# A decoder kernel on one core: the context load of the second layer is issued one step earlier, behind the weight load

## The chip, the core and the metric

The kernel runs on one core of a Trainium2 chip. The core has four computing engines, each with its own instruction stream that it executes in order: PE (matrix products; PEld is its loading of weights), DVE (vector), ACT (activation functions), POOL; and SP, which here does nothing but issue DMA transfers. Engines wait for one another at semaphores: a wait holds up everything behind it on the same engine. The metric is the time of one execution on the device in microseconds (us), lower is better.

## The reference

A small decoder of two layers on 64 sequences ("batches") of 128 tokens and 256 features, in float32. Each of its six blocks adds to the residual stream x:

```
x = x + ssm(layernorm(x))                        # layer 0: a state-space block
x = x + cross_attention(layernorm(x), ctx)       # 16 heads
x = x + recurrence(layernorm(x))                 # 64 sequential steps, one for each batch
x = x + attention(rms_norm(layernorm(x)))        # layer 1: 16 heads, 4 of keys and values
x = x + cross_attention(layernorm(x), ctx)       # one head; q = x Wq, k = ctx Wk, v = ctx Wv
x = x + experts(layernorm(x))                    # 8 experts, 2 for each token, and a shared one
```

The recurrence runs over the 64 batches as its time, so its last state is known only when all of layer 0 is done; its output is h = tanh(x Wo + c_final Uo + b).

## The kernel before

The residual stream stays in on-chip memory (x_res). The program is a row of phases with a barrier between them: "start", "layer0", "layer1", "route", "experts". The change lies in the phase "layer1". It handles one batch at a time and pipelines the batches: every engine runs a list of steps, and in step i it does a piece of batch i, another of batch i-1, and so on. The helper `pipeline(eng, lag, step)` (L162) unrolls the first lag+1 steps, loops over the rest up to 64, and unrolls lag more to drain. The order within a step is written out by hand for every engine, and only semaphores tie the engines' steps together.

For each batch, SP issues three loads in this phase, into one buffer each:

- `load_output(b)`, L1542 (128 KB): the part of the recurrence's output that was stored in DRAM in layer 0. It waits for s_u, the signal that DVE's `s_head` (L1828) has read the buffer for the batch before. `s_head` waits for this load; in DVE's step, it stands second.
- `load_weights(b)`, L1546 (60 KB): the b-th of 64 pieces of the experts' weights. It waits for w2_lo, DVE's `weights_low` (L1894) of the piece before; ACT's `weights_high` (L1801) reads it first.
- `load_context(b)`, L1551 (128 KB): the context of the second cross-attention. It waits for d_vmm, the signal that PE's `d_project` (L1602 to L1610; L197, then L191) has read the buffer for the batch before. `d_project` of the same batch reads it.

The lines that the text speaks of, in their order around a step: DVE's `s_head` L1828; DVE's low halves L1816, which PE's `s_out` (L177 to L179, 128x256) and `s_project` (128x384) need; PE's `s_transpose` L1576; PE's scores L627, DVE's row maxima L634, ACT's exponents L644, PE's turning of them L663, and their copies L670 on ACT and L675 on DVE; DVE's rotary products L1846 and L1852; ACT's `s_values` L1720; PE's turning of q and k L1587 and ACT's copies L1726 and L1728; PE's `d_project`, L197 (q and k) and L191 (v). d_vmm comes with the last instruction of L191.

Engines don't run the same step number at the same time. DVE's step i runs beside PE's step i-1: `s_head(i-1)` is near the start of DVE's step i, and `d_project(i-4)` near the end of PE's step i-1.

Of the kernel before, what the change touches and what calls it, by code (L numbers as in the profile page):

```python
# [124 lines left out]
def decoder(nc, args, xo_dram, cum_dram, table, out):  # L125
# [4 lines left out]
    with ExitStack() as stack:  # L130
# [19 lines left out]
        def past(count):  # L150

            return not isinstance(count, int) or count > 0

        def live(b):

            return not isinstance(b, int) or 0 <= b < NB

        def tile(dram, b):

            return dram[b] if isinstance(b, int) else dram[ds(b, 1)].rearrange("o t d -> t (o d)")  # L160

        def pipeline(eng, lag, step, once={}, tail=None):  # L162

            for i in range(lag + 1):
                step(i)
                if i in once:
                    once[i]()
            with eng.Fori(lag + 1, NB) as i:
                step(i)
            for i in range(NB, NB + lag):  # L170
                step(i)
                if tail:
                    tail(i)
# [189 lines left out]
        with phase("start") as block:  # L363
            @block.sync
            def _(e):
                e.dma_start(w_dt[:, :, :], dt_in).then_inc(S["dt_loaded"], 16)
                e.dma_start(const[:, :], table[:, 0:C_END]).then_inc(S["const_loaded"], 16)
                e.dma_start(small[:, :], small_in).then_inc(S["small_loaded"], 16)
                e.dma_start(rows[:, :], rows_in).then_inc(S["small_loaded"], 16)
                e.wait_ge(S["x_loaded6"], 16)  # L370
                e.dma_start(w0p[:, 0:2560], plain_in[:, 0:2560]).then_inc(S["in_loaded"], 16)
                e.dma_start(staged[:, 0:1024], split_in[:, 0:1024]).then_inc(S["out_loaded"], 16)
                e.dma_start(staged[:, 1024:3072], split_in[:, 1024:3072]).then_inc(S["cross_loaded"], 16)
                e.dma_start(w0p[:, 2560:6144], plain_in[:, 2560:6144]).then_inc(S["forget_loaded"], 16)
                e.wait_ge(S["p_kept"], 1)
                e.dma_start(cum_dram.rearrange("(k c) (h t) -> (c h) k t", k=NT // P, h=NH),
                            cumT.rearrange("p (k t) -> p k t", t=P)).then_inc(S["p_stored"], 16)
# [1157 lines left out]
        with phase("layer1") as block:  # L1535
            @block.sync
            def _(e):
                e.dma_start(dbv_row, dbv).then_inc(S["l1_bias"], 16)

                def load_output(b):  # L1540
                    if past(b): e.wait_ge(S["s_u"], b)
                    e.dma_start(s_xo_, tile(xo_dram, b)).then_inc(S["s_xo"], 16)  # L1542

                def load_weights(b):
                    if past(b): e.wait_ge(S["w2_lo"], b)
                    e.dma_start(w_piece, experts_in[b] if isinstance(b, int) else experts_in[ds(b, 1)].rearrange("o p n -> p (o n)"))\  # L1546
                        .then_inc(S["w2_load"], 16)

                def load_context(b):
                    if past(b): e.wait_ge(S["d_vmm"], b)  # L1550
                    e.dma_start(d_ctx_, tile(ctx, b)).then_inc(S["d_ctx"], 16)  # L1551

                def step(i):
                    b = i
                    if live(b):
                        load_output(b)
                    b = i - 3
                    if live(b):
                        load_context(b)
                    b = i - 2  # L1560
                    if live(b):
                        load_weights(b)

                pipeline(e, 3, step)
                e.wait_ge(S["s_proj"], NB)
                e.dma_start(t_table, table[:, C_END:R_END]).then_inc(S["t_table"], 16)

# [968 lines left out]
```

## Time and profile before

| | us |
|---|---|
| median of 3 executions | 3365.52 (3363.57 to 3366.08) |
| the profiled execution | 3366.08 |
| its span, from the first to the last instruction | 3364.1 |
| PE busy in the span | 3045.8 (91%) |
| DVE busy | 2667.6 (79%) |
| ACT busy | 2253.0 (67%) |
| POOL busy | 695.8 (21%) |
| mean granted clock of PE | 0.963 |

The span's 40 slices are 84.1 us each; the phase "layer1" lies in slices 23 to 35. DMA is nowhere the bound in it: about 20 GB/s. The granted clock is given as a share of 2.4 GHz; it has two levels, 1.00 and 0.50, and a stretch with both shows a number between them. In the rows below, a number in square brackets behind an instruction is the time for which its engine stood idle ahead of it, and the name behind the arrow is what ended that.

### The profile page before, as it was taken

Reading aid. Unit: us, or ns where it says so; the run is one execution under the profiler, and the core shown is the slowest. Engines: PE = TensorE matmul, PEld = TensorE weight load, DVE = VectorE, ACT = ScalarE, POOL = GpSimd, SP = SyncE. Lnnn points to the kernel's source line nnn. Section 1 sums busy time; section 2 is a strip of 40 time slices with the busy share of each in tenths; the row PEclk is TensorE's granted clock in tenths of the full one; section 3 lists DMA queues with packets and bytes.
Section 4 is the critical chain, followed back from the end, with each engine's and each line's share of the span. In section 5 each row is a group of like instructions: output and inputs, shape, how many; then the busy total and the mean of one; then the engine's idle time right before and its main releaser. Section 6 shows DMA issues by size and latency. Waiting matters only on the chain. (4 is left out here: it accounts for less than half of the span.)

```text
span 3364.1 us, 90305 instructions
## 1 busy us (share of the span) xinstructions
PE 3045.8 (91%) x26647; PEld 2631.5 (78%) x26648; DVE 2667.6 (79%) x7670; ACT 2253.0 (67%) x8327; POOL 695.8 (21%) x874
## 2 busy tenths in 40 slices
PE   6699999999999999999997788888888889598998
PEld 4588888888888888888886677777777777487998
DVE  5688888888888888888884577777777777787776
ACT  4477777777777777777774677777777777243333
POOL 0122222222222222222221111111111111033333
PEclk8799999999999999999999899999999999699999
DMA  5111111111111111111110000000000000023443
GB/s 202 36 42 41 43 48 47 41 41 41 43 49 47 41 41 41 42 48 48 41 42 11 25 20 23 19 19 21 21 19 19 23 19 19 11 104 116 136 138 88
DMA packets 128164, 161.51 MB, mean 48 GB/s; under 512 B 35027, under 2 KB 92000, under 8 KB 126560
## 3 DMA queue, kind: packets, MB, share of 16 engines
q1 hardware_dynamic: 117456, 126.94, 12.8%
q0 software_dynamic: 10640, 33.71, 2.6%
q8 instruction: 37, 0.61, 0.1%
q14 instruction: 31, 0.25, 0.0%
HBM read 102.60 MB, written 61.53 MB: 49 GB/s over the span
## 5 line engine op out<-in xcount | busy, mean ns | idle before, releaser
L644 ACT ACTIVATE work<-bank,att 128x128 f32<-128x128 f32 x2048 | 720.3, 377 | 76.8 <-DVE att L634 71.0
L644 ACT ACTIVATION_READ_ACCUMULATOR work<-bank,att 128x1 f32 x2048 | 445.2, 217 | 0.0
L634 DVE TENSOR_REDUCE att<-bank 128x4 f32<-128x512 f32 x512 | 335.1, 686 | 127.5 <-PE bank L627 127.5
L291 POOL TENSOR_TENSOR tiny<-tiny,const 128x1 f32<-128x1 f32 x384 | 222.2, 579 | 1029.1 <-DVE tiny L309 1023.7
L1149 DVE SCALAR_TENSOR_TENSOR work<-work,small 128x127 f32<-128x127 f32 (+2 forms) x1152 | 317.4, 346 | 75.8 <-ACT work L975 71.3
L627 PEld LDWEIGHTS bank<-work 32*128 32x128 f32 x4096 | 257.1, 191 | 123.5 <-issue 94.7
L663 PE MATMUL bank<-const,work 128*128 128x128 f32 x2048 | 321.4, 280 | 22.5 <-ACT work L644 18.6
L627 PE MATMUL bank<-work 32*128 32x128 f32 x4096 | 306.8, 289 | 37.4 <-ACT work L1728 26.0
L663 PEld LDWEIGHTS bank<-const,work 128*128 128x128 f32 x2048 | 237.8, 142 | 75.9 <-ACT work L644 38.7
L177 PE MATMUL bank<-w1r,workr 128*128 (+2 forms) x802 | 267.3, 333 | 0.3 <-issue 0.2
L177 PE MATMUL bank<-w0r,workr 128*128 128x256 f32 (+1 forms) x640 | 215.7, 337 | 36.1 <-DVE workr L1129 33.2
L197 PE MATMUL bank<-extra,w0p 128*128 128x128 f32 x1536 | 242.5, 281 | 2.7 <-ACT r_tfi_ L1041 1.7
L179 PE MATMUL bank<-w1r,workr 128*128 (+2 forms) x802 | 241.3, 301 | 0.0
L178 PE MATMUL bank<-w1r,workr 128*128 (+2 forms) x802 | 241.3, 301 | 0.0
L197 PE MATMUL bank<-d_state,w0p 128*128 128x128 f32 x1536 | 235.6, 276 | 0.0
L197 PEld LDWEIGHTS bank<-extra,w0p 128*128 128x128 f32 x1536 | 203.5, 193 | 11.1 <-ACT r_tfi_ L1041 2.1
L197 PEld LDWEIGHTS bank<-d_state,w0p 128*128 128x128 f32 x1536 | 203.7, 193 | 0.0
L179 PE MATMUL bank<-w0r,workr 128*128 128x256 f32 (+1 forms) x640 | 197.3, 308 | 0.0
L178 PE MATMUL bank<-w0r,workr 128*128 128x256 f32 (+1 forms) x640 | 196.9, 308 | 0.0
L197 PE MATMUL bank<-work,w0p 128*128 128x128 f32 x1536 | 185.8, 278 | 0.5 <-ACT work L961 0.5
L197 PEld LDWEIGHTS bank<-work,w0p 128*128 128x128 f32 x1536 | 180.4, 195 | 0.9 <-ACT work L961 0.9
L1387 POOL TENSOR_TENSOR x_res<-x_res,rows 128x256 f32 (+1 forms) x64 | 46.6, 728 | 597.0 <-DVE work L1132 597.0
(321 smaller groups left out, 8088.3 us busy)
## 6 DMA issues: line engine op xcount, KB each, us to landing
work<-decay_sums SPq DMA_DIRECT2D x128, 256.0 KB, 3.2
work<-pair_rows SPq DMA_DIRECT2D x91, 258.0 KB
pair_rows<-extra SPq DMA_DIRECT2D x128, 182.0 KB
work<-in_ctx SPq DMA_DIRECT2D x128, 128.0 KB, 2.0
x_res<-in_x POOLq DMA_DIRECT2D x8, 1024.0 KB, 13.9
recurrence_out<-r_xo_ SPq DMA_DIRECT2D x64, 128.0 KB, 1.7
work<-recurrence_out SPq DMA_DIRECT2D x64, 128.0 KB, 2.0
work<-in_experts SPq DMA_DIRECT2D x64, 60.0 KB, 1.9
```

Source lines behind the costliest of these rows:

```text
L177: pe.matmul(out_, lhs[0], rhs[0], start=first, stop=False)
L178: pe.matmul(out_, lhs[0], rhs[1], start=False, stop=False)
L179: return pe.matmul(out_, lhs[1], rhs[0], start=False, stop=last)
L197: last = pe.matmul(out_, w[:, k, n0:n0 + P], act[:, k, :], start=first and k == 0, stop=last_ and k == 1)
L291: e.tensor_tensor(y_, x_, const[:, C_ROOT:C_ROOT + 1], ALU.pow).then_inc(S[pre + "_rs"], 1)
L627: mm = e.matmul(sc_banks[g % 2][:, c:c + P], qT[32 * g:32 * g + 32, odd, blk, :], kT[32 * g:32 * g + 32, blk, :], start=True, stop=True)
L634: e.tensor_reduce(a_nm[:, 4 * g:4 * g + 4], sc_banks[g % 2][:, :].rearrange("p (h k) -> p h k", k=P), AX.X, ALU.max, negate=True).then_inc ...
L644: last = e.activation(Pb[g % 2][:, c * P:c * P + P], sc_banks[g % 2][:, c * P:c * P + P], ACT.Exp, bias=a_nm[:, 4 * g + c:4 * g + c + 1], ...
L663: last = e.transpose(pt_banks[g % len(pt_banks)][:, h * P:h * P + P], Pb[g % 2][:, h * P:h * P + P], ident)
L1149: last = e.scalar_tensor_tensor(out=m_acc[:, j, k:P], in0=m_raw_[:, j, 0:P - k], scalar=cw[:, j, CONV - 1 - k:CONV - k], in1=m_acc[:, j, k:P],
L1387: e.tensor_tensor(x_res[:, ds(b * D, D)], x_res[:, ds(b * D, D)], bo2_row, ALU.add).then_inc(S["c_x1b"], 1)
```

## The change

In SP's step of this phase, `load_context` is issued for batch i-2 in place of i-3 and stands behind `load_weights` in place of ahead of it. The pipeline on SP gets a lag of 2 in place of 3. No other engine's instructions change.

```diff
                     b = i
                     if live(b):
                         load_output(b)
-                    b = i - 3
+                    b = i - 2
+                    if live(b):
+                        load_weights(b)
+                    b = i - 2
                     if live(b):
                         load_context(b)
-                    b = i - 2
-                    if live(b):
-                        load_weights(b)
-
-                pipeline(e, 3, step)
+
+                pipeline(e, 2, step)
```

SP's loop before, which runs for steps 4 to 63; recurrence_out is the output load, in_ctx the context, in_experts the weight piece, and an ISA row ahead of a DMA holds its wait:

```order
L168 UNCONDITIONAL_BRANCH
L1542 ISA
L1542 DMA work<-recurrence_out 128x256
L1550 REGISTER_ALU
L1551 ISA
L1551 DMA work<-in_ctx 128x256
L1545 REGISTER_ALU
L1546 ISA
L1546 DMA work<-in_experts 128x120
L168 REGISTER_ALU
L168 COMPARE_AND_BRANCH
```

The same loop after, which runs for steps 3 to 63:

```order
L168 UNCONDITIONAL_BRANCH
L1542 ISA
L1542 DMA work<-recurrence_out 128x256
L1545 REGISTER_ALU
L1546 ISA
L1546 DMA work<-in_experts 128x120
L1551 ISA
L1551 DMA work<-in_ctx 128x256
L168 REGISTER_ALU
L168 COMPARE_AND_BRANCH
```

The context load went from the middle of the loop to its end, so the next instruction that issues a load behind it is the output load of the next step. Since its batch is one later at the same step, the order of the loads around the loop differs in one pair: output (i) then context (i-3) before, context (i-3) then output (i) after.

## Rows read from the trace of the kernel before

**Rows 1.** Stretches, cut at context loads: busy time of each engine, granted clock, DMA

```profile
core 0: us, PE busy (x) PEld busy (x) DVE busy (x) ACT busy (x) POOL busy (x), PEclk, DMA share, GB/s
1900.79:2826.84 926.05, 824.41 (x7897) 699.53 (x7895) 700.88 (x2176) 702.79 (x3128) 140.79 (x236) 0.97 0.07 21
...
2099.48:2114.78 15.30, 13.57 (x137) 11.49 (x135) 11.92 (x37) 11.84 (x54) 2.37 (x5) 1.00 0.08 21
2114.78:2133.30 18.52, 16.79 (x137) 14.42 (x135) 13.00 (x40) 13.29 (x59) 2.64 (x5) 0.82 0.06 17
...
2148.43:2165.32 16.89, 15.13 (x137) 12.82 (x135) 13.00 (x40) 13.02 (x59) 2.64 (x5) 0.90 0.07 19
2165.32:2182.03 16.71, 15.05 (x137) 12.81 (x135) 11.91 (x37) 12.25 (x54) 2.37 (x4) 0.90 0.07 19
```

**Rows 2.** Timeline of SP's queue: start, us, engine, line, issue

```profile
2401.96 0.33 SPq L1551 DMA_DIRECT2D work<-in_ctx  x1
2402.54 0.33 SPq L1546 DMA_DIRECT2D work<-in_experts  x1
2403.39 0.34 SPq L1542 DMA_DIRECT2D work<-recurrence_out  x1
```

**Rows 3.** Waits of SP's queue in the stage: us in total, times, longest

```profile
SPq L1551 <- PE bank L191: 824.1, 60, 16.5
```

**Rows 4.** L1542: landing of its 59 issues within the stage, then of all 64

```profile
DMA to landing us min/median/max: 1.9/2.0/2.1
...
DMA to landing us min/median/max: 1.9/2.0/2.6
```

**Rows 5.** Timeline of one step at full clock: start, us, engine, line, operation

```profile
2400.74 1.05 PE L191 MATMUL bank<-w1p,work 128*128 128x256 f32 x4
...
2402.34 0.42 DVE L1828 TENSOR_TENSOR work<-work,rows 128x256 f32<-128x256 f32 x1
...
2403.42 0.44 PE L1576 MATMUL bank<-const,work 128*128 128x128 f32 x2
2403.52 1.29 DVE L634 TENSOR_REDUCE att<-bank 128x4 f32<-128x512 f32 x2 [0.42 <-PE bank L627]
...
2403.61 0.36 PE L177 MATMUL bank<-w_s,workr 128*128 128x256 f32 x1
...
2407.19 0.42 PEld L663 LDWEIGHTS bank<-const,work 128*128 128x128 f32 x4 [0.28 <-ACT work L644]
...
2407.73 0.36 ACT L1801 ACTIVATE w1r<-work 128x120 f32 x1
2407.89 0.69 DVE L675 COPY work<-bank 128x512 f32<-128x512 f32 x1 [0.83 <-PE bank L663]
...
2410.00 0.34 DVE L1852 TENSOR_TENSOR work<-bank,const 128x64 f32<-128x64 f32 x2
...
2410.38 0.22 ACT L1720 ACTIVATE work<-bank 128x64 f32<-128x64 f32 x1 [2.29 <-DVE work L1852]
...
2412.63 1.16 PE L627 MATMUL bank<-work 32*128 32x128 f32 x16 [0.44 <-ACT work L1728]
...
2413.82 1.29 DVE L634 TENSOR_REDUCE att<-bank 128x4 f32<-128x512 f32 x2 [0.47 <-PE bank L627]
...
2414.26 1.95 PE L197 MATMUL bank<-work,w1p 128*128 128x128 f32 x16
...
2416.04 1.05 PE L191 MATMUL bank<-w1p,work 128*128 128x256 f32 x4
```

**Rows 6.** Timeline of PE: two waits elsewhere, in the fill and ahead of it

```profile
1884.03 1.11 PE L663 MATMUL bank<-const,work 128*128 128x128 f32 x4 [2.29 <-ACT work L644]
...
1820.22 0.63 PE L663 MATMUL bank<-const,work 128*128 128x128 f32 x4 [1.54 <-ACT extra L670]
```

**Rows 7.** Stretches with and behind the first of these waits, and behind the second

```profile
1876.50:1883.10 6.60, 3.00 (x54) 2.37 (x53) 4.90 (x15) 2.87 (x12) 0.55 (x1) 1.00 0.05 12
1883.30:1890.00 6.70, 5.60 (x33) 5.01 (x33) 2.34 (x6) 4.31 (x22) 0.00 (x0) 0.50 0.07 20
...
1820.30:1830.00 9.70, 8.45 (x91) 7.48 (x92) 2.93 (x9) 4.34 (x16) 0.55 (x1) 1.00 0.05 16
```

More of the change, by code:

```diff
@@ L1556, in step @@
                         load_output(b)
-                    b = i - 3
-                    if live(b):
-                        load_context(b)
                     b = i - 2
@@ L1562, in step @@
                         load_weights(b)
-                pipeline(e, 3, step)
+                    b = i - 2
+                    if live(b):
+                        load_context(b)
+                pipeline(e, 2, step)
                 e.wait_ge(S["s_proj"], NB)
```

## The prediction

> **What bounds the kernel now.** I read the profile page by stages first, then only the stage that the change touches: the second layer's attention stage, in which SP's queue issues three loads per batch: the recurrence output O (L1542), the weight piece W (L1546) and the context C (L1551). The view of stretches [rows 1] gives its length: from the first C that waits to the sixtieth, 926.05 us for 59 steps, a mean of 15.70. Most steps take 15.30, with PE busy for 13.57 of it; a few take 16.7 to 18.5, and those are the ones in which the granted clock is below 1.00, so PE ran part of them at 1.2 instead of 2.4 GHz. The long fall cost 18.52 - 15.30 = 3.22 us, the two short ones 1.59 and 1.41, a mean of 1.50. The falls together cost 15.70 - 15.30 = 0.40 a step.
>
> What sets the 15.30 is read from the timeline of one step [rows 5], each line's idle time and releaser. The step is a ring through three engines with hardly any slack: DVE's maxima (L634), ACT's exponents, PE's turn (L663, 0.28 idle for the exponents), DVE's copy (L675, 0.83 idle for that turn), DVE in sequence to the rotary product L1852, ACT's L1720 (2.29 idle for it), PE's turns of q and k, the scores L627 (0.44 idle for ACT), the next maxima L634 (0.47 idle for L627), then on PE the projections L197 and L191. The end of L191 is the signal d_vmm; call it T0. The first one shown is at 2400.74 + 1.05 = 2401.79, the next at 2417.09.
>
> SP is not on that ring yet. Its timeline [rows 2] has C at 2401.96, 0.17 after T0, W 0.58 later and O 0.85 after W (between those two lies the turn of the loop). SP's waits [rows 3] say that C is what the queue stands at: 60 times, 824.1 us, 13.7 each, all for L191. So in each step SP stands almost the whole step at C, for the projection of the batch before. O has gone out just ahead of that standstill: the one issued at 2403.39 is read by the L1828 a step after 2402.34, at about 2417.6. It lands in 2.0 us [rows 4] and lies ready for some 12.
>
> **The change.** Nothing is added or removed on the compute engines: 64 O, 64 W and 64 C remain. In the loop body C moves to the end and is that of the batch one later. The cyclic order was O(i), C(i-3), W(i-2); it becomes C(i-3), O(i), W(i-2). C(i-3) still waits for the same d_vmm, so C itself goes out when it did. What is new is who stands behind it: O(i), in the queue's order, cannot go out before that T0. Before, O(i) went out about a step earlier. One O behind each C that waits: O(4) to O(63), 60 times [rows 3]. The first four are free, and the last three steps have no O.
>
> When does O land now? T0 + 0.17 to C, + 0.85 through the loop's turn to O (the W-to-O distance, since the turn now lies behind C), + 2.0 to landing, + 0.1 for DVE to wake (an estimate on the high side of the 0.03 to 0.04 between a releaser's end and its follower's start, as from L1852 to L1720 and from L627 to L634 in rows 5): T0 + 3.1. L1828, which reads O, started at 2402.34, T0 + 0.55 [rows 5]. So DVE, which executes in order, stands for 2.55 us at L1828, and behind it stand the low half L1816 that PE's output projection L177 needs, and the maxima L634. L634 idled 0.42 for PE's scores there, which the stall uses up. The rest, 2.13 us, goes round the ring: every link after L634 is one that the row shows waiting for its predecessor (0.28, 0.83, 2.29, 0.44, 0.47 idle), and L191's end moves by the same amount. The next T0 then holds the next O. Thus the stall is paid per step, not once: 60 x 2.13 = 128 us.
>
> Bounds of that term: with only C-to-W's 0.58 between C and O and the shortest landing, 1.9, it is 1.78 a step; with the longest landing of the stage's fill, 2.6, it is 2.73 [rows 2, 4]. A zero needs L1828 to be off the ring (below). I take 2.13, as 2.0 is the median of the 59 landings in the stage.
>
> W now waits behind O: T0 + 0.17 + 0.85 + 0.58 = T0 + 1.6, lands some 2 us later at T0 + 3.6; L1801 reads it at 2407.73, T0 + 5.9, and moves back with the ring. It costs nothing; without that cover ACT would wait. C lands at T0 + 2.2 and L197 wants it at 2414.26, T0 + 12.5: nothing. The one loop step fewer in the queue's prologue and drain: nothing, SP idles there.
>
> **What the stall does to the clock.** PE finishes L1576 at 2403.86, T0 + 2.07, and its next work, L177 at 2403.61 before, moves by 2.13 to 2405.74: a wait of 1.9 us in every step, where PE's waits in rows 5 are below 0.5. The trace has such waits at full clock elsewhere. One of 2.29 us in the stage's fill [rows 6] came in a stretch at 1.00, and the clock was 0.50 right behind it [rows 7]. One of 1.54 us was followed by 1.00 [rows 6, 7]. Mine lies between, but beside it stand the step's own small waits, and the steps of today, which have only these, already lose the clock now and then [rows 1]. I take one short fall per step, 1.50 us. The fall strikes right after the stall, when PE works off L177 to L663 nearly without a pause, so slower matmuls make L663 late for L675, which is on the ring.
>
> By the Trainium skill, "TensorE: Matmul & The Clock Gate", section "HAM oscillation — how this bites in real kernels", only idle gaps longer than this stall bring PE's clock down; by that rule the steps keep their clock and only the stall is paid, which is the first rival below. Rows 6 and 7 speak against it with the fall behind 2.29 us.
>
> The sum: a step of 15.30 + 2.13 + 1.50 = 18.93 in place of the mean of 15.70 (I let the new falls take the place of the old ones), 3.23 x 60 = 194 us. The profiled execution took 3366.08 us, 0.6 over the median of the runs; 3366.08 + 194 = 3560. With the bounds 1.78 and 2.73 and falls of 1.41 and 1.59, steps of 18.49 to 19.62: 3533 to 3601.
>
> **The rivals.**
> - The stall alone. The clock behaves as now: 15.70 + 2.13, 128 us, 3494. For it: the 1.54 us wait without a fall, the rule just told. Against it: the fall behind 2.29 us.
> - The stall with heavier falls: a long one, or two short ones, in each step. 15.30 + 2.13 + 3.22 = 20.65, 4.95 x 60 = 297, 3663. For it: the 18.52 us step shows that a fall can last, and the step's old weak spot ahead of L627 remains. Against it: two of the three falls shown are short, and PE at half speed has no waits left.
> - The stall is hidden: O is asked for late enough, L1828 being off the ring. Then 3366, no change. Against it: L1828 starts 0.55 after T0 in each step, O needs 3.1, and only 0.42 idle time follows it on DVE.
> - Faster. Each step's waits are shifted, and the falls of today vanish: 0.40 x 60 = 24 us less, 3342. It decides as soon as what the stall adds to a step is below 0.40, so a stall of below 0.42 + 0.40 = 0.82 in place of 2.55. The shortest landing alone is 1.9, so this needs L1828 off the ring as well.
>
> **How the numbers follow.** Forecast 0.58, stall alone 0.20, heavier falls 0.15, hidden 0.04, faster 0.03. The range reaches from below the stall alone, 3480 (60 x 1.78 = 107 gives 3473 at its own lowest), to 3640, half way into the heavier falls; it leaves out the last two cases and most of the heavier one. About 0.2%, 7 us, is what a measurement here tells from no change; faster 0.03, same 0.04, slower 0.93.
>
> **What would show it.** After: DVE's L1828 idle about 2.5 us in 60 steps, released by the landing of O; O issued 0.85 after C and never ahead of it; SP still at C for L191, now for longer than 13.7; PE idle near 1.9 us ahead of L177; steps of 17.4 where the clock is 1.00 and near 19 where it falls; a mean granted clock in this stage clearly below 0.97, and layer 0 and the experts unchanged. If L1828 shows no wait, the forecast is wrong at its first step. If it shows one and the steps stay at 15.3, the ring has slack that I did not see. If steps are 17.4 throughout, the clock part is wrong.

## The result, and the profile after

The changed kernel takes 3588.38 us (3585.07 to 3595.01), the kernel before 3365.51: a ratio of 1.0666, with a 95% interval of 1.0647 to 1.0684. Slower, as forecast; 3560 was predicted, with a range of 3480 to 3640. The profiled execution took 3588.54 us, 222.5 over that of before. The stretch from the second context load to the sixty-first, which answers to the first line of [rows 1], grew from 926.05 to 1148.80 us, by 222.8: the whole loss lies in this stage, and the rest of the program is as it was.

The view of stretches, of the changed kernel; the columns are those of [rows 1]: first the stage, then four of its steps:

```profile
1897.95:3046.75 1148.80, 944.86 (x7897) 812.67 (x7895) 706.40 (x2178) 722.47 (x3133) 141.44 (x236) 0.86 0.06 17
2374.60:2391.98 17.38, 13.74 (x137) 11.49 (x135) 11.57 (x36) 10.82 (x48) 2.11 (x4) 1.00 0.07 19
2391.98:2410.70 18.72, 15.21 (x136) 13.07 (x135) 11.98 (x37) 12.08 (x54) 2.37 (x5) 0.91 0.06 17
2410.70:2430.42 19.72, 16.49 (x137) 14.41 (x135) 12.42 (x38) 13.40 (x59) 2.64 (x5) 0.83 0.05 16
2448.78:2470.11 21.33, 17.95 (x137) 15.81 (x135) 12.42 (x38) 13.65 (x59) 2.64 (x5) 0.76 0.05 15
```

A step at full clock is 17.38 us where it was 15.30. The others are longer the lower the granted clock is, and the stage's mean clock is 0.86 where it was 0.97. The mean step is 1148.80 / 59 = 19.47.

The timeline of SP's queue, of the changed kernel (start, us, engine, line, issue), against [rows 2]:

```profile
2391.97 0.33 SPq L1551 DMA_DIRECT2D work<-in_ctx  x1
2392.83 0.34 SPq L1542 DMA_DIRECT2D work<-recurrence_out  x1
2393.41 0.33 SPq L1546 DMA_DIRECT2D work<-in_experts  x1
```

The output load now follows the context load, 0.86 behind it, and so does not leave before the end of L191. SP's waits, against [rows 3] (us in total, times, longest), show the same standstill, grown with the step:

```profile
SPq L1551 <- PE bank L191: 1057.9, 60, 22.3
```

The timeline of the step that begins at 2391.97, of the changed kernel, against [rows 5] (in brackets the idle time ahead and its releaser):

```profile
2390.76 1.05 PE L191 MATMUL bank<-w1p,work 128*128 128x256 f32 x4
...
2393.44 0.44 PE L1576 MATMUL bank<-const,work 128*128 128x128 f32 x2
...
2394.93 0.43 DVE L1828 TENSOR_TENSOR work<-work,rows 128x256 f32<-128x256 f32 x1 [2.48 <-DMA work<-recurrence_out]
2395.27 0.42 DVE L1816 TENSOR_TENSOR workr<-work,workr 128x256 fp32r<-128x256 f32 x1
2395.61 1.28 DVE L634 TENSOR_REDUCE att<-bank 128x4 f32<-128x512 f32 x2
2395.74 0.38 PE L177 MATMUL bank<-w_s,workr 128*128 128x256 f32 x1 [1.86 <-DVE workr L1816]
...
2401.33 0.69 DVE L675 COPY work<-bank 128x512 f32<-128x512 f32 x1 [2.12 <-PE bank L663]
```

The end of L191 is 2391.81. L1828 starts 3.12 later, where 3.1 was worked out, idle for 2.48 and released by the landing of the output load. L634 no longer idles: its 0.42 is used up. PE waits 1.86 ahead of L177. The last row is the second part of the loss: L675 waits 2.12 us for PE's turn L663, where it waited 0.83 before, since PE runs slowly behind its wait. The view of stretches shows that fall and, in the next step, two of them:

```profile
2394.10:2397.40 3.30, 1.54 (x11) 1.31 (x12) 2.47 (x6) 1.34 (x8) 0.00 (x0) 1.00 0.14 41
2397.50:2400.80 3.30, 3.30 (x14) 3.20 (x14) 1.48 (x5) 2.28 (x12) 0.55 (x1) 0.51 0.00 0
...
2411.20:2414.40 3.20, 1.50 (x19) 1.15 (x19) 0.92 (x3) 1.89 (x7) 0.00 (x0) 1.00 0.34 101
2414.60:2417.90 3.30, 3.30 (x15) 3.30 (x14) 2.39 (x6) 2.75 (x15) 0.00 (x0) 0.50 0.00 0
2418.00:2424.70 6.70, 5.27 (x68) 4.34 (x68) 5.17 (x22) 3.94 (x15) 1.57 (x3) 1.00 0.00 0
2424.80:2428.10 3.30, 3.30 (x20) 2.90 (x18) 2.13 (x6) 1.90 (x10) 0.15 (x1) 0.51 0.00 0
```

In these two steps the granted clock stands at 2.4 GHz while PE waits for the stall, and at 1.2 GHz soon after. In the second it falls once more, at 2424.8, late in the step where the scores L627 run. That is where it fell in the kernel before, too; here the scores of one of its steps, and the stretches around them:

```profile
2159.10 1.58 PE L627 MATMUL bank<-work 32*128 32x128 f32 x16 [0.43 <-ACT work L1728]
...
2156.30:2159.60 3.30, 2.25 (x20) 1.72 (x22) 2.87 (x13) 2.70 (x10) 1.03 (x2) 1.00 0.00 0
2159.60:2163.00 3.40, 3.40 (x21) 3.00 (x20) 2.18 (x6) 1.86 (x10) 0.25 (x1) 0.51 0.00 0
```

Not every step is like these two. The step that begins at 2374.60 (first view above) has the wait ahead of L177 and no fall at all. The one that begins at 2586.18 has the wait, then full clock, and a long fall only at the scores. PE's waits ahead of L177 in three steps, and the clock of that last one:

```profile
2378.37 0.38 PE L177 MATMUL bank<-w_s,workr 128*128 128x256 f32 x1 [2.04 <-DVE workr L1816]
...
2414.30 0.38 PE L177 MATMUL bank<-w_s,workr 128*128 128x256 f32 x1 [1.70 <-DVE workr L1816]
...
2589.83 0.38 PE L177 MATMUL bank<-w_s,workr 128*128 128x256 f32 x1 [1.92 <-DVE workr L1816]
...
2586.18:2606.65 20.47, 16.96 (x136) 14.42 (x135) 11.99 (x37) 12.29 (x53) 2.38 (x4) 0.83 0.05 16
2589.90:2598.80 8.90, 7.32 (x74) 5.91 (x74) 7.53 (x26) 6.08 (x28) 1.28 (x2) 1.00 0.00 0
2598.90:2602.30 3.40, 3.40 (x21) 3.00 (x22) 1.81 (x5) 1.42 (x7) 0.55 (x1) 0.50 0.00 0
2602.30:2605.70 3.40, 3.40 (x17) 3.31 (x17) 1.66 (x5) 2.57 (x16) 0.55 (x1) 0.50 0.00 0
```

The clock of the whole stage, read in stretches of 0.4 us, sorts the 59 steps; "late" is at the scores or just behind them, and a long fall keeps PE at 1.2 GHz for about twice the time of a short one:

| falls in the step | steps | mean length, us |
|---|---|---|
| none | 8 | 17.37 |
| one, behind the stall | 18 | 18.38 |
| behind the stall, and a short one late | 7 | 19.78 |
| a long one late, none behind the stall | 17 | 20.50 |
| behind the stall, and a long one late | 9 | 21.35 |

That is 34 falls behind the stall, with 116 us at 1.2 GHz, and 33 late ones, with 201 us. The kernel before has 13 falls in its 59 steps, all late, with 58 us.

### The profile page after: what moved, and what is told of

It reads as the page before. It is cut to its first block and busy times, and to the rows that moved or that the text cites. A ratio compares the mean times of both kernels' runs of the same rounds, so it can differ in the third digit from the quotient of the medians.

```text
span 3586.5 us, 90255 instructions
## 1 busy us (share of the span) xinstructions
PE 3162.9 (88%) x26647; PEld 2741.3 (76%) x26648; DVE 2672.9 (75%) x7670; ACT 2273.4 (63%) x8327; POOL 697.3 (19%) x874
## 5 line engine op out<-in xcount | busy, mean ns | idle before, releaser
L634 DVE TENSOR_REDUCE att<-bank 128x4 f32<-128x512 f32 x512 | 334.6, 685 | 94.7 <-PE bank L627 94.7
L627 PEld LDWEIGHTS bank<-work 32*128 32x128 f32 x4096 | 273.2, 202 | 120.4 <-issue 98.2
L663 PE MATMUL bank<-const,work 128*128 128x128 f32 x2048 | 338.6, 291 | 21.1 <-ACT work L644 17.9
L627 PE MATMUL bank<-work 32*128 32x128 f32 x4096 | 325.0, 301 | 35.8 <-ACT work L1728 26.1
L663 PEld LDWEIGHTS bank<-const,work 128*128 128x128 f32 x2048 | 256.7, 149 | 67.8 <-ACT work L644 29.0
L177 PE MATMUL bank<-w1r,workr 128*128 (+2 forms) x802 | 267.7, 334 | 0.3 <-issue 0.2
L177 PE MATMUL bank<-w0r,workr 128*128 128x256 f32 (+1 forms) x640 | 215.7, 337 | 35.8 <-DVE workr L1129 32.9
L177 PE MATMUL bank<-w_s,workr 128*128 128x384 f32 (+1 forms) x256 | 109.2, 427 | 119.3 <-DVE workr L1816 115.3
L1828 DVE TENSOR_TENSOR work<-work,rows 128x256 f32<-128x256 f32 x64 | 27.2, 425 | 220.9 <-DMA work<-recurrence_out 220.9
```

What stands on the lines that cost most here:

```text
L177: pe.matmul(out_, lhs[0], rhs[0], start=first, stop=False)
L627: mm = e.matmul(sc_banks[g % 2][:, c:c + P], qT[32 * g:32 * g + 32, odd, blk, :], kT[32 * g:32 * g + 32, blk, :], start=True, stop=True)
L634: e.tensor_reduce(a_nm[:, 4 * g:4 * g + 4], sc_banks[g % 2][:, :].rearrange("p (h k) -> p h k", k=P), AX.X, ALU.max, negate=True).then_inc ...
L663: last = e.transpose(pt_banks[g % len(pt_banks)][:, h * P:h * P + P], Pb[g % 2][:, h * P:h * P + P], ident)
```

## The experiments

The theory has two parts: the output load stands behind the context load in SP's queue, and each step pays for that on the ring; and PE's wait of 1.9 us brings its clock down. Most of the kernels below move one thing; the last ones combine two. The runs of the kernel before lie between 3359 and 3366 us on the different chips, so the ratios are compared.

**The order without the shift.** The kernel before, with weights ahead of the context:

```diff
                     b = i
                     if live(b):
                         load_output(b)
-                    b = i - 3
-                    if live(b):
-                        load_context(b)
                     b = i - 2
                     if live(b):
                         load_weights(b)
+                    b = i - 3
+                    if live(b):
+                        load_context(b)
```

Expected: 

> The kernel before, with the weight load moved ahead of the context load but the context left at batch i-3 (lag 3): the order change alone, without the shift by one batch. My theory: the output load still goes out a step before it is read, the stall on L1828 is absent; 3366 us within 0.3%, steps of 15.30 at full clock. Rival (the context load standing last in the step is what costs, by landing late for L197): about 3588.

Measured: 3359.58 us, ratio 1.000 (0.999 to 1.0009). SP's timeline:

```profile
2381.66 0.33 SPq L1551 DMA_DIRECT2D work<-in_ctx  x1
2382.63 0.34 SPq L1542 DMA_DIRECT2D work<-recurrence_out  x1
2390.91 0.33 SPq L1546 DMA_DIRECT2D work<-in_experts  x1
2396.98 0.33 SPq L1551 DMA_DIRECT2D work<-in_ctx  x1
```

This reads like the changed kernel's, context then output, but it is another output load: the one at 2382.63 is read a step later, not at once. The order of weights and context costs nothing; the shift by one batch, which puts the context load of a batch ahead of the output load three batches later, does. (The shift without the order was not tried: by the waits in the code it would stand still, as the weights would stand behind a context load that waits for PE's `d_project`, that for ACT, and ACT for the weights.)

**More of it.** The changed kernel, with one issue more between L191's end and the output load:

```diff
-                    e.dma_start(d_ctx_, tile(ctx, b)).then_inc(S["d_ctx"], 16)
+                    for c in range(2):
+                        e.dma_start(d_ctx_[:, c * P:c * P + P], tile(ctx, b)[:, c * P:c * P + P]).then_inc(S["d_ctx"], 16)
...
-                    e.wait_ge(S["d_ctx"], 16 * (b + 1))
+                    e.wait_ge(S["d_ctx"], 32 * (b + 1))
```

Expected: 

> The changed kernel, with the context loaded by two DMAs of half the columns each, so that one more issue stands between the end of L191 and the output load. My theory: the output load goes out 0.35 to 0.6 us later, the wait of L1828 grows by that, a step at full clock goes from 17.4 to 17.8 to 18.0, and 60 steps add 20 to 36 us to 3588: 3608 to 3624, somewhat more or less as the clock falls. Rival (the output load's place does not set the step): 3588, no change.

Measured: 3640.08 us, ratio 1.0836 (1.0818 to 1.0854). Slower, so the output load's place sets the step, but by 0.0170 of 3364, 57 us, over the change where 20 to 36 were expected. SP's timeline has

```profile
2400.63 0.85 SPq L1552 DMA_DIRECT2D work<-in_ctx  x2
2401.99 0.34 SPq L1542 DMA_DIRECT2D work<-recurrence_out  x1
```

and, in the view of stretches, that step and the next:

```profile
2400.60:2419.70 19.10, 15.18 (x137) 13.12 (x135) 11.58 (x36) 10.94 (x48) 2.10 (x4) 0.91 0.06 17
2419.70:2441.50 21.80, 17.86 (x136) 15.72 (x135) 12.42 (x38) 13.61 (x59) 2.64 (x5) 0.77 0.05 15
```

The output load goes out 1.36 behind the context load in place of 0.86, and from the fourth step of the stage on, each has a fall. How the 57 us split was left to a later run.

**The output load on another queue.** The changed kernel, with SP freed of the output load; ACT issues it at the start of its step:

```diff
             @block.sync
...
-                    b = i
-                    if live(b):
-                        load_output(b)
...
             @block.scalar
...
                 def step(i):
+                    b = i
+                    if live(b):
+                        load_output(b)
                     b = i - 5
                     if live(b):
                         d_exp(b)
```

Expected: 

> The changed kernel, with the output load issued from ACT's queue at the start of its step, so that it does not stand behind the context load; SP's order of weights and context is that of the change. My theory: L1828 no longer waits, steps of 15.3 at full clock, 3366 plus at most 60 times ACT's issue of some 0.4 us: 3366 to 3390. Rival (the context at batch i-2 behind the weights costs by itself): stays at 3588.

Measured: 3488.75 us, ratio 1.039 (1.0373 to 1.0408). The expectation missed. L1828 waits no more (1.4 us in all, once), yet the steps take 17.3 to 18.9, 17.7 in the mean. The timeline of ACT and PE in that kernel (the lines are shifted; L1739 is `d_exp`, L1614 PE's turn of its result):

```profile
2399.09 0.41 ACT L1712 ACTIVATE work<-work 128x256 f32<-128x256 f32 x1
2399.59 0.35 ACTq L1708 DMA_DIRECT2D work<-recurrence_out  x1
2400.17 0.37 ACT L1739 ACTIVATE work<-bank,tiny 128x128 f32<-128x128 f32 x1 [0.67 <-issue]
...
2400.68 0.33 PE L1614 MATMUL bank<-const,work 128*128 128x128 f32 x1 [0.82 <-ACT work L1739]
```

and its clock there, in the view of stretches:

```profile
2399.20:2402.40 3.20, 1.92 (x18) 1.48 (x20) 2.25 (x9) 2.38 (x9) 1.27 (x2) 0.98 0.14 41
2402.60:2405.80 3.20, 3.20 (x18) 2.80 (x17) 2.02 (x5) 1.83 (x10) 0.00 (x0) 0.52 0.00 0
```

ACT stands 0.67 us at the issue, on the ring, and PE's wait for it lies late in the step, at the place where the clock of the kernel before fell now and then. Here it falls late in the step in 56 of 59: the step pays the issue and a fall. Either this is all, or the context's new place costs something too.

**The same, in ACT's idle time.** The issue is moved ahead of the exponents of the first group, where ACT waits 0.88 us for the maxima:

```diff
-                    b = i
-                    if live(b):
-                        load_output(b)
                     b = i - 5
                     if live(b):
                         d_exp(b)
...
+                    b = i
+                    if live(b):
+                        load_output(b)
                     b = i - 2
                     if live(b):
                         att1["exponents"](e, b, 0)
```

Expected: 

> The changed kernel, with the output load issued from ACT's queue directly ahead of the exponents of the first group, where ACT stands idle 0.88 us for the maxima, and not at the start of its step, where the issue held up L1742 and was paid. My theory: neither the output load nor ACT's issue is on the ring now, steps are 15.3 at full clock and the ratio to before is 1.000 to 1.005. Rival (the context at batch i-2 behind the weights costs by itself, and the 3489 of the run before shows that rest): ratio near 1.04.

Measured: 3366.19 us, ratio 1.0004 (0.9994 to 1.0013); L1828 waits 2.2 us in all. So the change's order on SP costs nothing once the output load doesn't stand in it: its standing behind the context load is the cause of the whole loss, and the run before had paid for ACT's issue and the falls that came with it.

**PE kept busy in the stall.** The changed kernel, with matmuls on PE that fill the wait ahead of L177; they write a bank that L177 overwrites:

```diff
+                def filler(b, n, k):
+                    if not isinstance(b, int):
+                        for _ in range(n):
+                            e.matmul(bank[k][:, D:2 * D], ident, const[:, 0:D], start=True, stop=True)
...
                         s_transpose(b)
                     b = i - 3
                     if live(b):
+                        filler(b, 6, 1)
                         s_out(b)
```

Expected: 

> The changed kernel, with six matmuls of 128x256 (some 1.6 us at full clock, their result overwritten) on PE between the transposes L1576 and the output projection L177, where it stands idle 1.9 us for the stalled DVE, in the looped steps. The stall stays, the idle PE goes. My theory: the clock falls cost their own 1148.8 - 59 x 17.4 = 122 us of the change's 223; without them steps are 17.4 throughout and the time is 3455 to 3500. Rival (the stall alone makes all of it, the clock only shows it): 3588 or more.

Measured: 3484.08 us, ratio 1.0371 (1.0353 to 1.0388). The stage:

```profile
1899.53:2949.56 1050.03, 955.34 (x8569) 827.20 (x8567) 706.81 (x2178) 711.94 (x3128) 141.19 (x236) 0.97 0.06 18
```

More work on PE, and 99 us less (0.0295 of 3364). The fillers ran longer than estimated, 2.4 us from their start to that of L177; that did not lengthen the step, as most were 17.4. L1828 still waits for the output load 61 times, 173.7 us in all. Of the stage's 67 falls 14 are left, and of some 317 us at 1.2 GHz 61. The filler stands in the stall alone, yet most of the late falls went with those behind it: 12 of 33 are left, in eight steps of 19.0 and four of 20.6.

**The old falls alone.** The kernel before, with a short filler at each of the two waits late in the step:

```diff
+                def filler(b, n, k, w=D):
+                    if not isinstance(b, int):
+                        for _ in range(n):
+                            e.matmul(bank[k][:, D:D + w], ident, const[:, 0:w], start=True, stop=True)
...
                     b = i - 1
                     if live(b):
+                        filler(b, 1, 2, P)
                         s_turn_qk(b)
...
                     b = i - 1
                     if live(b):
+                        filler(b, 1, 2, P)
                         att1["scores"](e, b, 0)
```

Expected: 

> The kernel before, with one filler matmul of 128x128 each ahead of the turns L1587 and of the scores L627 in the looped steps, where PE stands idle 0.45 and 0.44 us for ACT in each step; their results are overwritten. My theory: the clock of the kernel before falls because PE waits there, and the falls cost 0.40 us a step; without them every step is 15.3, 20 to 24 us less than before, a ratio near 0.993. Rival (the falls come from elsewhere): ratio 1.000, the falls remain; or 1.003 and more if the fillers delay the turns.

Measured: 3341.04 us, ratio 0.9928 (0.9914 to 0.9941), as the theory said; its looped steps all take 15.3.

**Both fillers on the changed kernel.** The changed kernel with the fillers of the two diffs above, together.

Expected: 

> The changed kernel with the six fillers in the stall, and the two late fillers of the run on the kernel before. My theory: all falls go, the stall alone is left, 60 steps of 17.4 in place of the mean of 15.70: about 100 us over before, 20 us less than with the fillers in the stall alone; ratio 1.030. Rival (the rest over 15.3 has another cause): ratio 1.037 as with the fillers in the stall alone.

Measured: 3468.48 us, ratio 1.0311 (1.0296 to 1.0327). The stage of the kernel before with late fillers, in the view of stretches:

```profile
1899.42:2801.59 902.17, 828.76 (x8120) 703.05 (x8118) 701.00 (x2177) 699.45 (x3129) 141.35 (x236) 1.00 0.08 21
```

and that of the changed kernel with both:

```profile
1899.22:2925.76 1026.54, 961.58 (x8793) 833.91 (x8791) 707.02 (x2178) 707.53 (x3128) 140.79 (x236) 1.00 0.07 19
```

Both run at full clock but for two falls in the first three steps of the second. The stall and the six fillers that fill it set them apart: 1026.54 - 902.17 = 124.4 us in 59 steps, 2.11 a step, or 2.07 (17.39 - 15.32) without the first three; 2.13 was predicted. The six fillers don't lengthen the step, as it took 17.38 at full clock without them. DVE's waits of the second, over 59 steps, show L1828 (L1836 there) with 146.4 / 59 = 2.48:

```profile
DVE work L1836 <- DMA work<-recurrence_out: 146.4, 59, 3.0
```

**More of it, without falls.** The context in halves, with both fillers.

Expected: 

> The changed kernel with both kinds of filler and the context in two halves: the dose of the run with halves, without the clock's falls. There the context's halves put the output load 0.51 us later and cost some 55 to 60 us over the change. My theory: 0.51 a step is the stall's growth, 60 x 0.51 = 31 us, and the rest of those 55 to 60 are falls of the clock; so with fillers the steps are 17.9 and the time is 31 us over the run with both fillers: ratio to before 1.040. Rival (halves cost more than their place in the queue, by the transfers themselves): ratio 1.048.

Measured: 3490.5 us, ratio 1.039 (1.0373 to 1.0407): 0.0079 of 3364, 27 us, over the kernel with both fillers. The rival's 1.048 is out. A little less than the 31 expected; the wait of L1828 grew by 0.44 a step, to 172.3 / 59 = 2.92. So of the 57 us that the halves cost on the changed kernel, some 27 are the stall and 30 the clock, each to within some 10 us by the intervals.

**A version that beats both.** The changed kernel, with the output load on ACT in its idle time and the late fillers.

Expected: 

> The changed kernel with the output load issued by ACT in its idle time, and the two late fillers. My theory: the change's order of SP costs nothing once the output load is off that queue, so this equals the kernel before with the late fillers: ratio near 0.993. Rival: it keeps a part of the change's loss, ratio above 1.005.

Measured: 3341.22 us, ratio 0.9931 (0.9917 to 0.9945). It equals the kernel before with the late fillers, so the two forms of the queue are worth the same, and both beat the kernel before by 0.7%.

## Why the prediction held, and where it missed

- **The queue.** Held. The output load left behind the context load and never ahead of it; SP stood at the context load for 17.6 us (1057.9 / 60), longer than 13.7.
- **The stall.** Held to within 0.1 us: L1828 3.12 after L191's end for 3.1, idle 2.48 where 2.55 was worked out, a step of 17.38 for 17.43; 2.07 to 2.11 a step for 2.13 between two kernels almost without falls. That the ring has no slack beyond L634's 0.42 was read from the waits, and the two kernels at full clock confirm it.
- **The clock falls behind the stall.** Held in part. PE's wait ahead of L177 is there in every step, and filling it gave back 99 us, so it does bring the clock down. But the clock fell soon after it in 34 of 59 steps only, and the wait's length does not decide it: 1.70 us was followed by a fall and 2.04 us was not. The Trainium skill's rule ("TensorE: Matmul & The Clock Gate", section "HAM oscillation — how this bites in real kernels") warns of idle gaps longer than these. In the changed kernel the waits were 1.4 to 2.1 us long, and most of the falls went when they were filled.
- **The size of the falls.** Missed; this is the term that was mis-sized. One short fall in each step, 1.50, was to take the place of the old falls' 0.40. The step's excess over full clock is (1148.80 - 59 x 17.38) / 59 = 2.09. The old falls did not give way: at their place the clock fell 33 times where it had fallen 13 times, for 201 us at 1.2 GHz in place of 58, more than behind the stall. Filling the stall took away most of these as well, so most of them, too, come of the stall; how a wait early in a step leads to a fall late in it, and what decides between the two places, no run shows. In time, the fillers in the stall gave back 99 us on a base of 3364 (1.0666 to 1.0371) and the late fillers on top of them 20 (1.0371 to 1.0311). The difference, 0.59 x 59 = 35 us, less 3 for the stall's 0.05 a step and 3 for one step counted too many, is the 28 us by which 3560 fell short.
- **How near it came.** In part luck. Only 18 of the 59 steps are the forecast's, with one short fall behind the stall, and those took 18.38 where 18.93 was worked out. 8 have no fall, and 33 are of the kind that the rival of heavier falls priced at 20.65; they took 19.78 to 21.35 in the mean of their groups. The average of all 59, 19.47, comes out near 18.93 all the same.
- **L1828's wait.** Expected near 2.5 in 60 steps. It was 2.48 behind a step without a fall late in it, but 215.0 us in 59 steps, 3.64, on average. Where the clock falls late in a step, L191 ends later while DVE is already waiting; with both fillers the mean is 2.48 again. The surplus is the clock's, not the queue's.
- **Covers.** The weights behind the output load and the context at its new place cost nothing, as the runs at 1.000 show, and ACT's L1801 never waits for the weights in the changed kernel. That moving the output load to ACT would cost no more than its issue was expected behind the result, and was wrong the first time: an issue on the ring, ahead of the place where the clock falls, cost over 120 us.

## What to carry to other kernels

An issuing queue executes in order: before a load is moved ahead by a batch, look up what its wait is for, in time and not by step number, and what then stands behind it. A load with a standstill belongs behind the loads whose data are wanted next, or on another queue at a place where that engine waits anyway. A wait of some 2 us on a ring is paid in every turn, and where it leaves PE idle the clock's fall can cost as much again; whether it does is told apart by filling the wait with matmuls that nobody reads.

## What was not expected of the hardware

- Useless matmuls made a kernel faster: 57 looped steps with two fillers each took the kernel before from 3364 to 3341 us, its clock in the stage from 0.97 to 1.00. They stand in waits of PE of 0.45 and 0.44 us; the first is gone with them, the second is 0.21.
- With the clock's falls a step can settle on a length of its own: from 2565.7 to 2668.2 five steps in a row took 20.5 us, and so did nine in a row from 2725.9 on (20.4 to 20.7), while before that the lengths went round from 17.4 to 21.3. In these steps the clock falls once, late and long, and not behind the stall. What holds it there was not tried.
